# Two W_out tiles in the last head stage, three o tiles in a ring, weights in pieces, and the router one tile behind

## The chip, the core and the metric

The kernel is one program on one core of a Trainium2 chip. The metric is the device time of one execution in microseconds; the median of three executions is given, and one further execution was profiled. TensorE does the matmuls (its records split into weight load, PEld, and matmul, PE), VectorE (DVE), ScalarE (ACT) and GpSimd (POOL) the rest; SyncE (SP) issues nearly all DMAs, in the order of its queue. Engines are tied by semaphores that only count up.

## The reference

One layer over T = 2048 tokens of width D = 512, in float32:

```python
mixed = silu(causal_conv(hidden @ W_qkv, 4 taps))       # q, k, v: 16 heads of 128
beta, g = sigmoid(hidden @ W_b), -exp(A_log) * softplus(hidden @ W_a + dt_bias)
o = gated_delta_rule(l2norm(q) * 128**-0.5, l2norm(k), v, g, beta)   # a scan over tokens
o = rmsnorm(o * silu(hidden @ W_z)) * norm_weight
x = layernorm(hidden + o.reshape(T, 2048) @ W_out)
s = x @ w_router.T                                      # 8 experts, the best two
y = sum over the two of softmax(top2(s)) * (silu(x @ gate_e) * (x @ up_e)) @ down_e
return layernorm(x + y)
```

## The kernel before

**Head stages.** The 16 heads are worked in NG = 4 groups of 4, the tokens in NB = 4 blocks of 512, so there are NS = 16 stages, group by group. A stage takes four chunks of 128 tokens through the delta rule: transposes of k, q and v (`KT`, `VT`), Gram products (`GR`), a triangular solve by blocks (`GATHER`, `B`, `ZB`, `ZT`, then `W0`, `Z0`, `W1`, `Z1`, `W2`, `Z2`), the state recursion (`KS`, `Y`, `KY`), and the norm and transpose of the output (`G`, `OT`), which is stored to `oT_d`, tile by tile. Between these steps TensorE does the projections of the next stage (`f`, a quarter of a 128-column tile each; `P` marks a tile's end) and VectorE the convolution (`c`). One list, `ORDER`, written out by hand, sets the order for all engines; each engine and SP's queue takes its own part of each step. `stage_steps(s)` turns it into steps. A group's weights lie in `W` (four kinds, q, k, v and z, of 1 MB each), and in the next to last block of a group SP loads each kind anew as soon as its last projection tile is through (`LAST_OF`, line 539). The blocks of x lie in `xb[0]` and `xb[1]`.

In the last stage (s = 15) no projections are left. SP loads W_out into `W` in one 4 MB transfer (line 508) and the output tile 0 (128 tokens, 16 heads, 1 MB) into `oin0` (line 511), which held the gates z. TensorE does W_out of tile 0 into `bank[0]` in the places of the projections behind `KS.0`: one head for an `f`, 16 in all (`OP`, line 568). Eight of these places lie ahead of `W0.0`, eight behind it. A head is a matmul of 128 x 128 by 128 x 512, recorded as two instructions.

**Router.** Another block of the program follows, and starts when all stores of the heads have landed. SP loads x tile 0, o tile 1, x tile 1, a table of zeros, nine constants, all gate, up and down weights of the experts (`wgu`, 6.3 MB, and `wd`, 3.1 MB, by their shapes; lines 1051 and 1052), and then, tile by tile, the o tile two ahead, x, and the store of the normed tile. TensorE waits for the constants, does W_out of tile 1 (`op`, line 1095), and then loops over the 16 tiles i: transposes of normed tile i (1105), half of W_out of tile i + 2, scores of tile i (1113), the other half, counts of tile i (1120, 1121). Two o tiles and two PSUM banks alternate. VectorE does `ln1` (add, statistics, norm; lines 1305 to 1297), `router` (ranks, 1312 on) and `slot` (1344 on), in the order `router(i)`, `slot(i)`, `ln1(i + 2)`. GpSimd takes the power of the variance (1239) and scatters the token numbers to their slots (1248), two scatters a tile. After the last tile come the table of expert tiles, the gathers, 39 expert tiles (1152, 1172), and the second norm.

Semaphores the text speaks of: `e_op` counts finished W_out tiles (it starts at 1), `w_s` the adds, `w_x1` the normed tiles, `w_sel` the choices, `pe_p` the projection tiles, `d_st` the stores to `oT_d`.

Of the kernel before, what the change touches and what calls it, by code (L numbers as in the profile page):

```python
# [11 lines left out]
P = 128  # L12
T, D = 2048, 512
H, HG = 16, 4
NG = H // HG
# [77 lines left out]
def stage_steps(s):  # L93
# [36 lines left out]
    chained = steps.index(("KS", 0))  # L130
    heads = iter(range(H))
    rest = []
    for n, step in enumerate(steps):
        if step[0] == "f" and n > chained:
            h = next(heads, None)
            if h is not None:
                rest.append(("OP", h))
        elif step[0] not in ("f", "P", "c", "S", "SC", "SEG", "GB"):
            rest.append(step)
    return rest + [("OP", h) for h in heads] + [("G", NC - 1), ("OT", NC - 1)]  # L140


def build(nc, xT, x_tok, w_qkvz, w_ba, conv_w, dt_b, a_log, norm_w, w_out, w_r, w_gu, w_dn, m_le,
# [11 lines left out]
    with ExitStack() as keep:  # L155
# [8 lines left out]
        m_wo, m_o0, e_op = sem("m_wo"), sem("m_o0"), sem("e_op")  # L164
        bank = [keep.enter_context(nc.psum_tensor(f"bank{i}", [P, 512], F32)) for i in range(8)]
        with ExitStack() as heads:
            pj = Projections(nc, heads, sem, bank, W, xb, oin0, d_w, d_x)
            with ExitStack() as ctx:
# [3 lines left out]
                        m_half, m_pow, m_eye, m_after, oT_d, ub_d, zb_d, g_d, pj, w_out, oin0, m_wo, m_o0, e_op)  # L172
        with ExitStack() as ctx:
            build_moe(nc, ctx, sem, bank, ident, x_tok, W, xb, oin0, m_o0, e_op, w_r, w_gu, w_dn, m_tri,
                      m_lt, m_ones, m_cap, m_tile, m_slot, m_tok, m_zero, oT_d, out)
# [258 lines left out]
def build_heads(nc, ctx, sem, bank, gates, ident, xT, w_qkvz, norm_w, m_half,  # L434
                m_pow, m_eye, m_after, oT_d, ub_d, zb_d, g_d, pj, w_out, oin0, m_wo, m_o0, e_op):
# [57 lines left out]
    with nc.Block() as block:  # L493
        @block.sync
        def _(sp):
# [3 lines left out]

            def stage(s):  # L500
# [51 lines left out]
        def _(pe):  # L552
            def stage(s):
                n0 = s * NC
                kq = qk[s % 2]
                for step, *a in stage_steps(s):
# [6 lines left out]
                    elif step == "OP":  # L563
                        if a[0] == 0:
                            pe.wait_ge(m_wo, 16)
                            pe.wait_ge(m_o0, 16)
                            pe.wait_ge(a_p, NS * NTILE)
                        mm = nc.tensor.matmul(bank[0][:, :], oin0[:, a[0], :], W[:, a[0] // KD, a[0] % KD, :],
                                              start=a[0] == 0, stop=a[0] == H - 1)
                        if a[0] == H - 1:  # L570
# [930 lines left out]
```

## Time and profile before

| | us |
|---|---|
| median of three runs | 2306.91 (2304.88 to 2311.85) |
| the profiled execution | 2308.95 |
| its span, first to last instruction | 2307.1 |
| TensorE matmul busy (share of the span) | 2118.8 (92%) |
| VectorE busy | 1390.9 (60%) |
| ScalarE busy | 1107.5 (48%) |
| GpSimd busy | 522.5 (23%) |
| mean granted TensorE clock | 0.957 of full |

Times in the rows below count from the start of the span. A busy share is a mean over stages with different limits; what a change in one stretch is worth is read in that stretch, from what its engines wait for. In a timeline, neighbouring instructions of one line are merged ("x16"), and brackets give the engine's idle time before them and what ended it. A matmul's end is modelled: successive records overlap by a fraction of a microsecond.

### The profile page before, as it was taken

Reading aid. Unit: us, or ns where it says so; the run is one execution under the profiler, and the core shown is the slowest. Engines: PE = TensorE matmul, PEld = TensorE weight load, DVE = VectorE, ACT = ScalarE, POOL = GpSimd, SP = SyncE. Lnnn points to the kernel's source line nnn. Section 1 sums busy time; section 2 is a strip of 40 time slices with the busy share of each in tenths; the row PEclk is TensorE's granted clock in tenths of the full one; section 3 lists DMA queues with packets and bytes.
Section 4 is the critical chain, followed back from the end, with each engine's and each line's share of the span. In section 5 each row is a group of like instructions: output and inputs, shape, how many; then the busy total and the mean of one; then the engine's idle time right before and its main releaser. Section 6 shows DMA issues by size and latency. Waiting matters only on the chain. (4 is left out here: it accounts for less than half of the span.)

```text
span 2307.1 us, 47062 instructions
## 1 busy us (share of the span) xinstructions
PE 2118.8 (92%) x17478; PEld 1309.8 (57%) x17478; DVE 1390.9 (60%) x3487; ACT 1107.5 (48%) x3660; POOL 522.5 (23%) x546
## 2 busy tenths in 40 slices
PE   8899999999999999999999999999964999869970
PEld 5456666665756566565756666575651555435540
DVE  2577676867777677767777786767641333412227
ACT  3557565665757566574756666575620000012210
POOL 0013121221303122130413122130320111111126
PEclk8999998999999999999999999999986999979995
DMA  3202021201101130210113020110307232123336
GB/s 153 61 11 59 14 74 47 78 21 46 57 11 58 45 97 16 56 47 20 56 47 97 12 60 21 46 38 11 115 15 260 83 110 102 45 69 101 103 102 202
DMA packets 128049, 153.64 MB, mean 67 GB/s; under 512 B 83232, under 2 KB 88992, under 8 KB 121072
## 3 DMA queue, kind: packets, MB, share of 16 engines
q1 hardware_dynamic: 121120, 132.00, 18.4%
q0 software_dynamic: 6704, 18.64, 2.7%
q8 instruction: 142, 2.33, 0.4%
q14 instruction: 83, 0.68, 0.1%
HBM read 110.86 MB, written 39.80 MB: 65 GB/s over the span
## 5 line engine op out<-in xcount | busy, mean ns | idle before, releaser
L217 PE MATMUL bank<-xb,W 128*128 128x512 f32 x1536 | 737.5, 605 | 8.0 <-DMA W<-in_w_qkvz 8.0
L251 DVE SCALAR_TENSOR_TENSOR acc<-raw,cw,acc 128x512 f32<-128x512 f32 x576 | 449.8, 783 | 67.7 <-ACT acc L240 58.5
L217 PEld LDWEIGHTS bank<-xb,W 128*128 128x128 f32 x1536 | 270.4, 191 | 226.5 <-issue 210.1
L1095 PE MATMUL bank<-W,oin 128*128 128x512 f32 x480 | 217.6, 607 | 28.4 <-DMA oin<-oT_d 16.8
L220 PE MATMUL bank<-W,xb 128*128 128x512 f32 x512 | 242.1, 602 | 0.0
L1095 PEld LDWEIGHTS bank<-W,oin 128*128 128x128 f32 x480 | 91.0, 195 | 133.3 <-issue 104.3
L949 POOL TENSOR_TENSOR o<-o,oin 128x512 f32<-128x512 f32 x32 | 44.3, 1383 | 507.7 <-DVE o L916 507.7
L949 POOL TENSOR_TENSOR o<-o,zs 128x512 f32<-128x512 f32 x32 | 43.7, 1367 | 488.0 <-DVE o L916 488.0
L237 ACT COPY hist<-bank 128x3 f32<-128x3 f32 x192 | 31.4, 164 | 243.7 <-PE bank L217 241.9
L220 PEld LDWEIGHTS bank<-W,xb 128*128 128x128 f32 x512 | 93.1, 191 | 96.2 <-issue 94.2
L240 ACT ACTIVATE acc<-bank,cw 128x512 f32<-128x512 f32 x192 | 135.5, 705 | 0.0
L604 PE MATMUL bank<-qk 128*128 128x256 f32 x512 | 123.3, 384 | 0.9 <-DVE UP L839 0.9
L1152 PE MATMUL bank<-wgu,xb 128*128 x312 | 116.2, 496 | 1.5 <-ACT xb L1212 1.5
L839 DVE SCALAR_TENSOR_TENSOR UP<-bank,ak,UP 128x256 f32<-128x256 f32 x256 | 105.9, 476 | 13.7 <-PE bank L604 13.7
L239 ACT COPY raw<-bank 128x512 f32<-128x512 f32 x192 | 113.9, 593 | 0.0
L604 PEld LDWEIGHTS bank<-qk 128*128 128x128 f32 x512 | 96.0, 193 | 26.1 <-issue 13.9
L765 ACT ACTIVATE qse<-bank,gates 128x128 f32<-128x128 f32 x256 | 73.0, 368 | 66.1 <-PE bank L680 66.1
L812 DVE TENSOR_TENSOR_SCAN gb<-gb,apart 128x128 f32<-128x128 f32 x256 | 98.0, 448 | 3.8 <-DMA apart<-in_m_after 3.7
L903 DVE SCALAR_TENSOR_TENSOR r<-bank,gates,vh 128x128 f32<-128x128 f32 x256 | 72.0, 344 | 44.1 <-PE bank L676 44.1
L937 POOL TENSOR_TENSOR pw<-n2e,powe 128x4 f32<-128x4 f32 x64 | 64.5, 1008 | 139.4 <-DVE n2e L817 138.0
L772 ACT COPY y<-bank 128x512 f32<-128x512 f32 x64 | 37.6, 587 | 117.2 <-PE bank L687 117.2
L861 DVE TENSOR_TENSOR tmp<-Zb,Ub 128x1 f32<-128x1 f32 (+14 forms) x240 | 72.1, 300 | 31.2 <-DMA Ub<-ub_d 16.5
(197 smaller groups left out, 3819.0 us busy)
## 6 DMA issues: line engine op xcount, KB each, us to landing
xb<-in_xT SPq DMA_DIRECT2D x16, 1024.0 KB, 6.0
W<-in_w_qkvz SPq DMA_DIRECT2D x16, 1024.0 KB, 5.3
gb<-g_d SPq DMA_DIRECT2D x16, 1024.0 KB, 8.5
oT_d<-oT SPq DMA_DIRECT2D x64, 256.0 KB, 2.4
oin<-oT_d SPq DMA_DIRECT2D x16, 1024.0 KB, 4.9
yg_d<-xb SPq DMA_DIRECT2D x39, 256.0 KB, 2.5
wgu<-in_w_gu SPq DMA_DIRECT2D x1, 6144.0 KB, 18.5
W<-in_w_out SPq DMA_DIRECT2D x1, 4096.0 KB, 13.9
```

What stands on the lines that cost most here:

```text
L217: mm = self.nc.tensor.matmul(b[:, :], self.W[:, u // HG, k, (u % HG) * P:(u % HG + 1) * P], x[:, k, :], start=k == 0, stop=k == KD - 1)
L220: mm = self.nc.tensor.matmul(b[:, :], x[:, k, u * P:(u + 1) * P], self.W[:, 3, k, :], start=k == 0, stop=k == KD - 1)
L239: self.nc.scalar.copy(rw[:, TAPS - 1:], b[:, :])
L240: self.nc.scalar.activation(ac[:, :], b[:, :], ACT.Copy, scale=self.cw[:, n // NB, u * TAPS + 3:u * TAPS + 4]).then_inc(self.a_p, 1)
L251: self.nc.vector.scalar_tensor_tensor(ac[:, :], rw[:, tap:tap + BT], self.cw[:, n // NB, u * TAPS + tap:u * TAPS + tap + 1], ac[:, :], ALU ...
L604: mm = nc.tensor.matmul(bank[4 + hp][:, (h % 2) * 2 * P:(h % 2 + 1) * 2 * P], kq[:, h, 0, tok], kq[:, h, :, tok], start=True, stop=True)
L765: ins = nc.scalar.activation(qse[:, h, :], bank[3][:, h * P:(h + 1) * P], ACT.Copy, scale=gates[:, s, Q_EG, c * HG + h:c * HG + h + 1])
L812: ins = nc.vector.tensor_tensor_scan(line, line, apart[:, :], BEFORE, ALU.add, ALU.mult)
L839: ins = nc.vector.scalar_tensor_tensor(UP[:, c, h, :, :], bank[4 + hp][:, (h % 2) * 2 * P:(h % 2 + 1) * 2 * P].rearrange("p (u i) -> p u i ...
L949: nc.gpsimd.tensor_tensor(of, of, zs[s % 2][:, c, :], ALU.mult).then_inc(p_u, 1)
L1095: mm = nc.tensor.matmul(bO[i % 2][:, :], oin[i % 2][:, h, :], wo[:, h, :], start=h == 0, stop=h == H - 1)
L1152: mm = nc.tensor.matmul(bGU[s % 2][:, 0:2 * FF], xgT[s % 2][:, k, :], wgu[:, bass.ds(e, 1), k, :].rearrange("p a n -> p (a n)"), start=k = ...
```

## The change

- W_out is loaded in four pieces, one per kind of weights, in stage 14, each as soon as the last projections of its kind are through; it waits on four semaphores instead of one.
- The o tiles form a ring of three: `xb[0]`, `xb[1]` and `oin0`. Tiles 0, 1 and 2 are loaded at the start of the last stage. The buffer `oin1` is gone, and the router uses `bank[5]` as a third PSUM bank for W_out.
- The last stage does W_out of tiles 0 and 1: all 16 heads of tile 0 ahead of `KS.0`, eight heads of tile 1 in the places behind `KS.0` (they are used up ahead of `W0.0`), and eight at the end of the stage, ahead of the last `G` and `OT`.
- The router block begins with W_out of tile 2, with the transposes, scores and counts of tiles 0 and 1 between its heads. From then on, beside W_out of tile i + 1, TensorE takes the counts of tile i - 1 and the transposes of tile i in the middle and the scores of tile i at the end.
- The experts' weights are loaded one expert at a time, in the first eight rounds of SP's loop, each behind the o tile three ahead.
- VectorE takes `ln1(i + 1)` ahead of `router(i)` and `slot(i)`; GpSimd takes the power for tile i + 1 ahead of the scatters of tile i.

The core of the diff:

```diff
     # stage_steps, last stage
+    out = [("OP", t, h) for t in range(2) for h in range(H)]
+    early, middle, late = out[:H], out[H:H + H // 2], out[H + H // 2:]
     rest = []
+    for step in steps:
+        if step == ("KS", 0):
+            rest += early
+            early = []
+        if step[0] == "f" and not early and middle:
+            rest.append(middle.pop(0))
         elif step[0] not in ("f", "P", "c", "S", "SC", "SEG", "GB"):
             rest.append(step)
-    return rest + [("OP", h) for h in heads] + [("G", NC - 1), ("OT", NC - 1)]
+    return rest + middle + late + [("G", NC - 1), ("OT", NC - 1)]
...
     # build_heads, SP
+            def load_o(t):
+                n = (NG - 1) * NTT + t
+                sp.wait_ge(d_st[n % 2], (n // 2 + 1) * 16)
+                sp.dma_start(oin[t], oT_d[t]).then_inc(m_o[t], 16)
...
                 if s + 1 == NS:
                     sp.wait_ge(pe_p, NS * NTILE)
-                    sp.dma_start(W[:, :, :, :].rearrange("p j k n -> p (j k) n"), w_out).then_inc(m_wo, 16)
-                    sp.wait_ge(d_st[0], ((NG - 1) * NTT // 2 + 1) * 16)
+                    load_o(0)
+                    load_o(1)
                     sp.wait_ge(p_u, s * NC)
-                    sp.dma_start(oin0[:, :, :], oT_d[0]).then_inc(m_o0, 16)
+                    load_o(2)
...
-                    if step == "P" and a[0] in LAST_OF and tb == NB - 2 and g + 1 < NG:
+                    if step == "P" and a[0] in LAST_OF and tb == NB - 2:
                         j = LAST_OF.index(a[0])
                         sp.wait_ge(pe_p, (s + 1) * NTILE + a[0] + 1)
-                        sp.dma_start(W[:, j, :, :], w_qkvz[g + 1, j]).then_inc(d_w[j], 16)
+                        if g + 1 < NG:
+                            sp.dma_start(W[:, j, :, :], w_qkvz[g + 1, j]).then_inc(d_w[j], 16)
+                        else:
+                            sp.dma_start(W[:, j, :, :], w_out[:, j * KD:(j + 1) * KD, :]).then_inc(m_wo[j], 16)
...
     # build_moe, SP
-            sp.dma_start(oin[1][:, :, :], oT_d[1]).then_inc(m_o[1], 16)
...
-            sp.dma_start(wgu[:, :, :, :], w_gu).then_inc(m_wgu, 16)
-            sp.dma_start(wd[0:FH, :, :, :], w_dn).then_inc(m_wd, 16)
             for i in range(NTT):
+                if i + 3 < NTT:
+                    sp.wait_ge(e_op, i + 2)
+                    sp.dma_start(oin[i % 3], oT_d[i + 3]).then_inc(m_o[i % 3], 16)
+                if i < E_:
+                    sp.dma_start(wgu[:, i, :, :], w_gu[:, i, :, :]).then_inc(m_wgu, 16)
+                    sp.dma_start(wd[0:FH, i, :, :], w_dn[:, i, :, :]).then_inc(m_wd, 16)
                 if i + 2 < NTT:
-                    sp.wait_ge(e_op, i + 2)
-                    sp.dma_start(oin[i % 2][:, :, :], oT_d[i + 2]).then_inc(m_o[i % 2], 16)
...
     # build_moe, TensorE
-            op(1, range(0, H))
-            for i in range(NTT - 2):
+            op(2, range(0, 6))
+            x_transposed(0)
+            op(2, range(6, 8))
+            scores(0)
+            op(2, range(8, 12))
+            counts(0)
+            x_transposed(1)
+            op(2, range(12, 14))
+            scores(1)
+            op(2, range(14, H))
+            for i in range(2, NTT):
+                if i + 1 < NTT:
+                    op(i + 1, range(0, H // 2))
+                counts(i - 1)
                 x_transposed(i)
-                op(i + 2, range(0, H // 2))
+                if i + 1 < NTT:
+                    op(i + 1, range(H // 2, H))
                 scores(i)
-                op(i + 2, range(H // 2, H))
-                counts(i)
-            for i in (NTT - 2, NTT - 1):
-                x_transposed(i)
-                scores(i)
-            for i in (NTT - 2, NTT - 1):
-                counts(i)
+            counts(NTT - 1)
...
     # build_moe, VectorE (and GpSimd alike with rs)
             for i in range(NTT):
+                if 2 <= i + 1 < NTT:
+                    ln1(i + 1)
                 router(i)
                 slot(i)
-                if i + 2 < NTT:
-                    ln1(i + 2)
```

## Rows read from the trace of the kernel before

**Rows 1.** Windows: stretch, its length, busy time and instructions of each engine, clock, DMA.
```profile
1664.00:1688.50 24.50, 8.56 (x32) 4.38 (x30) 10.73 (x39) 1.14 (x4) 0.00 (x0) 0.77 0.14 22
...
1688.50:1713.00 24.50, 24.17 (x512) 16.98 (x513) 9.10 (x28) 8.55 (x32) 4.52 (x5) 0.88 0.01 3
```
**Rows 2.** Timeline of TensorE, last head stage: start, duration, instructions, idle before.
```profile
1663.74 1.05 PE L676 MATMUL bank<-S,qk 128*128 128x128 f32 x8
...
1665.53 7.03 PE L568 MATMUL bank<-W,oin 128*128 128x512 f32 x16
1688.64 1.08 PE L616 MATMUL bank<-G,UP 32*32 32x32 f32 x64 [16.09 <-DVE G L869]
...
1712.16 1.05 PE L700 MATMUL bank<-y,kd 128*128 128x128 f32 x8
...
1730.83 1.06 PE L704 MATMUL bank<-y,UP 128*128 128x128 f32 x8
1737.80 1.12 PE L715 MATMUL bank<-ident,o 128*128 128x128 f32 x4 [5.92 <-POOL o L958]
```
**Rows 3.** Timeline of TensorE, router block.
```profile
1750.55 16.66 PE L1095 MATMUL bank<-W,oin 128*128 128x512 f32 x32 [11.63 <-DMA tokid<-in_m_tok]
...
1784.40 9.93 PE L1095 MATMUL bank<-W,oin 128*128 128x512 f32 x16 [16.76 <-DMA oin<-oT_d]
...
1802.29 0.63 PE L1105 MATMUL bank<-ident,x 128*128 128x128 f32 x4
1802.76 7.03 PE L1095 MATMUL bank<-W,oin 128*128 128x512 f32 x16
1809.63 0.95 PE L1113 MATMUL bank<-wr,x1T 128*128 128x8 f32 x8
...
1817.75 0.63 PE L1105 MATMUL bank<-ident,x 128*128 128x128 f32 x4
...
2002.94 0.28 PE L1120 MATMUL bank<-sel,lt 128*128 128x8 f32 x2
```
**Rows 4.** Timeline of all engines, from the last norm to the last scatters.
```profile
2004.98 0.69 DVE L1305 TENSOR_TENSOR s<-bank,xin 128x512 f32<-128x512 f32 x1
...
2008.36 1.00 PE L1105 MATMUL bank<-ident,x 128*128 128x128 f32 x4 [2.69 <-DVE x L1297]
...
2010.04 1.88 PE L1113 MATMUL bank<-wr,x1T 128*128 128x8 f32 x8 [0.68 <-ACT x1T L1202]
...
2014.31 0.17 DVE L1312 COPY sc<-bank 128x8 f32<-128x8 f32 x1
...
2015.96 0.60 PE L1120 MATMUL bank<-sel,lt 128*128 128x8 f32 x2 [3.20 <-DVE sel L1329]
...
2018.36 0.96 POOL L1248 DMA_INDIRECT tok_d<-tokid,slots  x1 [1.90 <-DVE slots L1353]
```
**Rows 5.** Windows, gate load to gate load: stages 2 and 10, then stage 14.
```profile
306.20:416.20 110.00, 107.25 (x993) 68.40 (x992) 75.47 (x176) 64.67 (x219) 25.00 (x26) 0.94 0.22 67
...
1134.60:1237.20 102.60, 101.36 (x993) 64.72 (x992) 75.38 (x176) 64.70 (x220) 25.02 (x26) 1.00 0.25 72
1544.00:1646.00 102.00, 100.81 (x993) 64.58 (x992) 75.50 (x176) 63.84 (x218) 24.40 (x26) 1.00 0.12 31
```
**Rows 6.** The page's DMA issues: tensors, count, KB each, median us to landing.
```profile
W<-in_w_qkvz SPq DMA_DIRECT2D x16, 1024.0 KB, 5.3
...
oin<-oT_d SPq DMA_DIRECT2D x16, 1024.0 KB, 4.9
```
**Rows 7.** Timeline of SP's queue: start and duration of an issue.
```profile
1644.50 0.43 SPq L508 DMA_DIRECT2D W<-in_w_out  x1
...
1748.55 0.43 SPq L1050 DMA_DIRECT2D tokid<-in_m_tok  x1
```
**Rows 8.** Timeline of VectorE, last head stage: it takes up the state product.
```profile
1680.86 1.11 DVE L903 SCALAR_TENSOR_TENSOR r<-bank,gates,vh 128x128 f32<-128x128 f32 x4
```
**Rows 9.** Windows: the instructions of line 568 (W_out) alone, during the solve.
```profile
1688.50:1713.00 24.50, 10.05 (x16) 2.80 (x16) 0.88 0.01 3
```

More of the change, by code:

```diff
@@ L163, in build @@
         d_x = [sem(f"h_dx{j}") for j in range(2)]
-        m_wo, m_o0, e_op = sem("m_wo"), sem("m_o0"), sem("e_op")
+        oin = [*(x[:, :, :].rearrange("p k (h i) -> p (k h) i", i=P) for x in xb), oin0[:, :, :]]
+        m_wo, m_o, e_op = [sem(f"m_wo{j}") for j in range(4)], [sem(f"m_o{j}") for j in range(3)], sem("e_op")
         bank = [keep.enter_context(nc.psum_tensor(f"bank{i}", [P, 512], F32)) for i in range(8)]
@@ L563, in stage @@
                     elif step == "OP":
-                        if a[0] == 0:
-                            pe.wait_ge(m_wo, 16)
-                            pe.wait_ge(m_o0, 16)
+                        t, h = a
+                        if h == 0:
+                            pe.wait_ge(m_o[t], 16)
                             pe.wait_ge(a_p, NS * NTILE)
-                        mm = nc.tensor.matmul(bank[0][:, :], oin0[:, a[0], :], W[:, a[0] // KD, a[0] % KD, :],
-                                              start=a[0] == 0, stop=a[0] == H - 1)
-                        if a[0] == H - 1:
+                        if t == 0 and h % KD == 0:
+                            pe.wait_ge(m_wo[h // KD], 16)
+                        mm = nc.tensor.matmul(bank[t][:, :], oin[t][:, h, :], W[:, h // KD, h % KD, :],
+                                              start=h == 0, stop=h == H - 1)
+                        if h == H - 1:
                             mm.then_inc(e_op, 1)
@@ L962, in _, with build_moe @@
                 stage(s)
-def build_moe(nc, ctx, sem, bank, ident, x_tok, W, xb, oin0, m_o0, e_op, w_r, w_gu, w_dn, m_tri,
+def build_moe(nc, ctx, sem, bank, ident, x_tok, W, xb, oin, m_o, e_op, w_r, w_gu, w_dn, m_tri,
               m_lt, m_ones, m_cap, m_tile, m_slot, m_tok, m_zero, oT_d, out):
@@ L1035, in build_moe @@
     q_r, q_init = sem("q_rstd"), sem("q_init")
-    bO, bX, bR, bC = bank[0:2], bank[2], bank[3], bank[4]
+    bO, bX, bR, bC = (*bank[0:2], bank[5]), bank[2], bank[3], bank[4]
     bGU, bXg, bHT, bY = bank[5:7], (bank[2], bank[7]), bank[3:5], bank[0:2]
@@ L1090, in op @@
                 if heads.start == 0:
-                    pe.wait_ge(m_o[i % 2], (i // 2 + 1) * 16)
-                    if i >= 2:
-                        pe.wait_ge(w_s, i - 1)
+                    pe.wait_ge(m_o[i % 3], (i // 3 + 1) * 16)
+                    if i >= 3:
+                        pe.wait_ge(w_s, i - 2)
                 for h in heads:
-                    mm = nc.tensor.matmul(bO[i % 2][:, :], oin[i % 2][:, h, :], wo[:, h, :],
+                    mm = nc.tensor.matmul(bO[i % 3][:, :], oin[i % 3][:, h, :], wo[:, h, :],
                                           start=h == 0, stop=h == H - 1)
@@ L1304, in ln1 @@
                 dve.wait_ge(m_x[i % 2], (i // 2 + 1) * 16)
-                nc.vector.tensor_tensor(s1[:, :], bO[i % 2][:, :], xin[i % 2][:, :], ALU.add).then_inc(w_s, 1)
+                nc.vector.tensor_tensor(s1[:, :], bO[i % 3][:, :], xin[i % 2][:, :], ALU.add).then_inc(w_s, 1)
                 dve.wait_ge(w_s, i + 1)
```

23 lines of the change are left out of this document (7 added, 16 removed).

## The prediction

> **What bounds the kernel now.** I read the chain of waits first, then the timeline of TensorE from the end of the head stages, then that of the other engines where TensorE stands still. Until 1664 us the head stages keep TensorE full and the change leaves them alone but for one. From there to the experts three stretches set the end.
>
> The first is the last head stage. The windows [rows 1] show TensorE busy for 8.56 of the 24.5 us up to 1688.5, then for 24.17 of the next 24.5. The timeline [rows 2] says why: after the state product of chunk 0 and eight heads of W_out it has no work until the transpose on VectorE releases it, 16.09 us later. VectorE waits there for the gather, the base-block elimination and the scatter of the triangular solve, not for TensorE. Then the solve runs packed with the other eight heads of W_out between its steps. At the end TensorE idles 5.92 us before the last transpose.
>
> The second is the start of the router. TensorE waits 11.63 us for the nine constants, does W_out of tile 1 in 16.66 us (the first matmuls at half clock), and then waits 16.76 us for o tile 2, whose load stands in the queue behind 9.2 MB of expert weights [rows 3]. After that the 14 tiles left follow at a period of 1817.75 - 1802.29 = 15.46 us, with W_out for most of it (half a tile 1809.63 - 1802.76 = 6.87 us) and no idle row between: TensorE's own work.
>
> The third is the tail. W_out is done at 2002.94 [rows 3]; the last scatter of slots starts at 2018.36 [rows 4], 15.42 us of vector chain, transposes and counts one after the other. Everything later (table, expert tiles, second norm) is not touched.
>
> **The change, part by part.**
>
> *W_out in pieces, during the stage before the last.* Each piece goes out when the last projection of its kind is through, in the same places of SP's queue where three earlier stages (the next to last block of each group) reload W. So the price can be read: those stages against the one that is changed now, from gate load to gate load [rows 5]: 102.60 and 110.00 us against 102.00. The new wait for projection tile 3 stands in SP's queue ahead of the gather of the triangular blocks; the gather and all behind it go out later, and TensorE then waits for the transposed blocks, which it did not in the unloaded stages. Bounds 0.6 and 8.0 us. The 110.00 has a mean granted clock of 0.94, the 102.60 one of 1.00. I take +1.0, near the lower, since the change itself brings the late gather and not the slow clock. The pieces land in about 5.3 us each, o tiles in 4.9 us [rows 6]; the o loads go out about where W_out did, at 1644.5 [rows 7]. What the first head needs is the last piece and o tile 0: 1644.5 + 5.3 + 4.9, at the latest 1655, ahead of the need at 1663.74. No wait; the other two tiles are wanted later still.
>
> *Sixteen heads moved ahead of the state product, eight behind it.* TensorE is free at 1663.74. Two half tiles are 13.74, the state products last to 1665.53 - 1663.74 = 1.79 more, eight heads 6.87: 1686.1, against 1688.64 when the transposed blocks come [rows 2, 3]. It fits with 2.5 us to spare, so costs nothing; the idle wait hides it. Without that cover it would cost its 13.7 us in full. The state product gets later by 13.7 us; VectorE takes it up at 1680.86 [rows 8], and it is there from about 1678.5.
>
> *Eight heads taken out of the solve.* Between 1688.5 and 1713 these heads hold TensorE for 10.05 us [rows 9], and in that stretch it is busy for 24.17 of 24.5 us [rows 1]. So they lie on the path, unless another chain follows close behind. What comes next is the copies on ScalarE and VectorE between the solve's steps, busy 8.55 and 9.10 us of the 24.5. Bounds 0 and 10.05. I take -8.0: the vector chain fills part of the gaps, and on the other side TensorE will have been working until about 1686 and begin the solve at full clock (2.4 GHz), where now it begins it at half (1.2 GHz) after the long idle time.
>
> *Eight heads added at the end.* From 1730.83 + 1.06 = 1731.89 they run 6.87 us, to 1738.8; the last transpose could go at 1737.80 [rows 2]. They fill the 5.92 us and overhang by 1.0. Cost +1.0; without the gap, 6.9.
>
> *One o load less at the start of the router block.* The constants' issues are 0.43 us each and the last of them starts at 1748.55, TensorE at 1750.55 [rows 3, 7]. One issue fewer is -0.4. Bounds 0, and 2 us if the 1 MB tile in front had slowed the constants too.
>
> *The front of the router.* W_out of tile 1 is gone and so is the wait for o tile 2: it is there before the block starts. The next tiles: tile 3 is loaded ahead of any weights, tile 4 behind 1.15 MB of them, an eighth of what stood ahead before, and is wanted a tile and a half later. From then on a load goes out when its buffer is free, with two tiles of 15.46 us before it is needed, against 4.9 us of landing. The 16 weight pieces are 16 issues of 0.43 us in a queue that otherwise waits for the norm, two a tile; the third bank only loosens a wait that no row shows. Both cost nothing under the 15.46 us, and 0.9 us a tile if SP ever became what TensorE waits for. TensorE's time from its start S: the first tile 16.66 (cold, as now), its groups of transposes, scores and counts 15.46 - 2 x 6.87 = 1.72, a second transposes and scores at most 0.63 + 0.95 = 1.58; then 13 tiles at 15.46 = 200.98; less the last scores 0.95. W_out is done at S + 220.0. Now it is 2002.94 - 1750.55 = 252.4. That is -32.4. Bounds: -29, if one more cold restart (9.93 against 6.87 us for half a tile [rows 3]) comes in, and -34, if the 1.58 disappears behind W_out.
>
> *The router one tile behind.* In TensorE's queue the counts of the tile before now stand in the middle of the next W_out, and W_out's second half is queued behind their wait; the table and the scatter wait for that in turn. VectorE does the norm of the new tile (2004.98 to 2008.36, 3.4 us) and then the ranks of the old one (2014.31 to 2015.96, 1.65 us) [rows 4]: 5.0 us after W_out's end. TensorE comes to the counts 0.8 + 6.87 us after it. Cover 2.6 us, cost nothing. GpSimd now takes the norm's power before the scatter; it is off the path.
>
> *The tail.* After the last W_out: norm 3.4, ranks 1.65: counts at +5.1; their two matmuls of 0.60 overlap, 1.0; then transposes to scores' end 2010.04 + 1.88 - 2008.36 = 3.56, so +9.7; from there to the scatter 2018.36 - 2014.31 = 4.05 [rows 4]: +13.7 against 15.42. That is -1.7; bounds -3 and 0.
>
> Sum: +1.0 - 8.0 + 1.0 - 0.4 - 32.4 - 1.7 = -40.5 us. The profiled execution took 2308.95 us (its span 2307.1 and 1.85 around it), so 2268.4; it lies 2.0 above the median of the runs, so 2266.4, which I give as 2266.
>
> **The rivals.**
>
> *The clock falls in the last two stages.* Without wide matmuls between its steps the solve is small matmuls with waits; if TensorE goes to 1.2 GHz there, what the missing heads save is spent. For it: the stage with 110.00 us, where the reload's wait was followed by a clock of 0.94. Against it: the other reload stage at 1.00 [rows 5]. Price: the reload at 8.0 instead of 1.0, or the solve saving 2 and not 8: 2272 to 2279, middle 2274. The Trainium skill, "TensorE: Matmul & The Clock Gate", section "HAM oscillation — how this bites in real kernels", says that waits between short bursts send the clock back to half, so that each burst starts cold. By that rule the rival is the likely case; the trace shows it for one reload of the two in the rows.
>
> *The heads in the solve were under cover.* ScalarE's copy chain holds the solve as long as TensorE did. Then only 0 to 2 of the 8.0 come: 2272 to 2274. For it: ScalarE has to clear its squares before each copy of y. Against it: the 24.17 us [rows 1].
>
> *The fill does not fit.* 24 heads ahead of the solve at half clock take twice their 20.6 us, less the 2.5 to spare: the solve is late by up to 18 us, 2270 to 2284. For it: an o tile or a piece that lands late. Against it: full clock on the eight heads that stand there now (7.03 us for eight [rows 2]).
>
> *The counts hold W_out (slower).* If the norm and ranks of two tiles took more than TensorE's cover, each of the 13 tiles would wait, with W_out queued behind. To lose the 41 us, the wait must be 3.1 us a tile, so the chain 5.0 + 2.6 + 3.1 = 10.7 us after W_out's end, twice what the rows give. Time from there: above 2307.
>
> *The rest does not notice.* The gain comes back in the expert tiles, because something other than the table releases them: then near 2306. Nothing shows it; the gathers wait for the scatters.
>
> **How the numbers follow.** Forecast, all as summed with one or two us of play: 0.55 (2260 to 2270). Clock falls 0.20, heads under cover 0.12, fill does not fit 0.06, experts do not notice 0.02, counts hold 0.03; 0.02 for what I did not see. 0.3% is 7 us, about what runs of this kernel can tell from no change. Faster by more than that: 0.94; within: 0.03; slower: 0.03. For 8 in 10 the range must take in the clock and the cover, so up to 2279, and below the forecast's own end by the bounds of front and tail: 2258.
>
> **What would show it.** Right: no idle row of 16 us before the solve's first matmul; 24 heads ahead of it; the router's first W_out row some 8 us after the block's start with no wait for o behind it; 13 equal periods of 15.46; about 14 us from W_out's end to the last scatter. Wrong: a granted clock at half between the transpose and the first y; a wait of TensorE on the choice or the norm within W_out; a stage before the last of 105 us or more; a gap at the last transpose wider than now.

## The result, and the profile after

The changed kernel takes 2275.02 us (median of 4 runs, 2271.04 to 2288.28) against 2309.38 for the kernel before in the same series: a ratio of 0.9864, with an interval of 0.9839 to 0.9889. 2266 was forecast, with 2258 to 2279 as the range. The profiled execution took 2272.6 us with a span of 2270.8, 36.3 less than the span before (2307.1).

Stretch by stretch, from one marker row of the profile to the same row in the other profile (the gate load is SP's, the scatter GpSimd's, the others are TensorE's; the qk product is the Gram product `GR`; KY.1 is the second state update, KY.3 the last, each in the last stage):

| stretch | before | after | change | forecast |
|---|---|---|---|---|
| start to gate load of stage 14 | 1543.99 | 1540.33 | -3.66 | 0 |
| gate load to the last qk product of stage 15 | 117.92 | 122.93 | +5.01 | +1.0 |
| from there to the solve's first matmul | 26.73 | 26.82 | +0.09 | 0 |
| solve's first matmul to KY.1 | 23.52 | 21.01 | -2.51 | -8.0 |
| KY.1 to the second product of KY.3 | 18.67 | 18.76 | +0.09 | 0 |
| from there to the last transpose | 6.97 | 7.76 | +0.79 | +1.0 |
| last transpose to the router's first W_out | 12.75 | 12.26 | -0.49 | -0.4 |
| front of the router, to W_out's end | 252.39 | 218.76 | -33.63 | -32.4 |
| W_out's end to the last tile's scatter | 15.42 | 13.70 | -1.72 | -1.7 |
| the rest | 288.74 | 288.47 | -0.27 | 0 |

The first line isn't the change's: stage 2, untouched by it, took 110.00 us at a mean clock of 0.94 in the profile of before [rows 5] and 104.39 at 1.00 in this one, and it takes either value in other runs of the same code:

```profile
306.53:410.92 104.39, 101.42 (x993) 64.78 (x992) 75.34 (x176) 64.65 (x219) 24.98 (x26) 1.00 0.23 70
```

Without it the change is worth -32.6 and not -40.5, profile against profile. Two terms are missed, both in the last two head stages; the router came out as worked out.

The timeline of TensorE after, with stage 14's solve, the last stage, the router and its end:

```profile
1591.12 0.79 PE L628 MATMUL bank<-G,UP 32*32 32x32 f32 x64 [0.98 <-DVE G L881]
...
1595.37 0.18 PE L640 MATMUL bank<-WL,G 32*32 32x32 f32 x1 [1.88 <-issue]
...
1680.60 7.03 PE L580 MATMUL bank<-W,xb 128*128 128x512 f32 x16
1690.08 0.74 PE L628 MATMUL bank<-G,UP 32*32 32x32 f32 x64 [2.45 <-DVE G L881]
...
1693.94 0.27 PE L637 MATMUL bank<-G,WL 32*32 32x32 f32 x3 [2.00 <-issue]
...
1711.09 1.16 PE L712 MATMUL bank<-y,kd 128*128 128x128 f32 x8
...
1729.85 1.06 PE L716 MATMUL bank<-y,UP 128*128 128x128 f32 x8
1730.74 7.03 PE L580 MATMUL bank<-W,xb 128*128 128x512 f32 x16
1737.61 0.60 PE L727 MATMUL bank<-ident,o 128*128 128x128 f32 x4
1749.87 7.16 PE L1106 MATMUL bank<-W,oin 128*128 128x512 f32 x12 [11.66 <-DMA tokid<-in_m_tok]
...
1775.74 0.63 PE L1116 MATMUL bank<-ident,x 128*128 128x128 f32 x4
...
1791.20 0.63 PE L1116 MATMUL bank<-ident,x 128*128 128x128 f32 x4
...
1968.63 0.95 PE L1124 MATMUL bank<-wr,x1T 128*128 128x8 f32 x8
```

It answers [rows 2, 3]. The wait of 16.09 us ahead of the solve is down to 2.45: 24 heads fit. In the router there is no wait for o, and the period is 1791.20 - 1775.74 = 15.46. The wait for the constants (11.66) is as it was. Two gaps of 1.88 and 2.00 us stand within runs of 32x32 matmuls, with no releaser ("issue": TensorE waited for nothing that the profile shows); in the kernel before the first was 1.01 and the second wasn't there. The last scatter, on GpSimd's timeline, answers [rows 4]:

```profile
1982.33 0.96 POOL L1268 DMA_INDIRECT tok_d<-tokid,slots  x1 [4.00 <-DVE slots L1371]
```

SP's queue in stage 14 (gate load, first piece of W_out, store of the triangular blocks and the load behind it, gather), after and then before:

```profile
1540.33 0.37 SPq L522 DMA_DIRECT2D gb<-g_d  x1
...
1565.21 0.33 SPq L549 DMA_DIRECT2D W<-in_w_out  x1
1565.64 3.85 SPq L527 DMA_DIRECT2D ub_d<-UP  x8
1571.98 0.34 SPq L533 DMA_DIRECT2D Ub<-ub_d  x1
...
1584.85 3.76 SPq L541 DMA_DIRECT2D G<-zb_d  x8
1588.65 0.45 SPq L549 DMA_DIRECT2D W<-in_w_out  x1
```

```profile
1543.99 0.37 SPq L515 DMA_DIRECT2D gb<-g_d  x1
...
1565.51 3.75 SPq L520 DMA_DIRECT2D ub_d<-UP  x8
1570.51 0.34 SPq L526 DMA_DIRECT2D Ub<-ub_d  x1
...
1583.39 3.76 SPq L534 DMA_DIRECT2D G<-zb_d  x8
```

The gather starts 44.5 us behind the gate load; before it was 1583.39 - 1543.99 = 39.4. Of the 5.1 us, 3.8 are the store's: it goes out 25.3 us behind the gate load, right behind the piece and its wait, where it was 21.5. The other 1.3 lie between the store and the load behind it (6.3 us instead of 5.0), while the piece is in flight. The windows after (columns as in [rows 1]): gate load to last qk product, the heads ahead of the solve, the solve to KY.1, and the middle of it alone:

```profile
1540.33:1663.26 122.93, 116.31 (x1060) 75.98 (x1058) 86.88 (x206) 75.31 (x291) 32.94 (x35) 0.96 0.26 85
...
1663.50:1690.00 26.50, 24.14 (x72) 12.11 (x71) 12.63 (x43) 1.14 (x4) 0.00 (x0) 1.00 0.13 20
...
1690.08:1711.09 21.01, 17.98 (x489) 16.44 (x489) 8.23 (x25) 7.01 (x27) 2.69 (x4) 0.68 0.01 3
...
1692.50:1705.00 12.50, 10.47 (x190) 9.59 (x191) 4.41 (x14) 3.65 (x12) 0.00 (x0) 0.50 0.01 3
```

and the first of these stretches in the kernel before:

```profile
1543.99:1661.91 117.92, 113.15 (x1059) 74.70 (x1057) 86.92 (x206) 74.99 (x291) 32.98 (x35) 0.99 0.22 71
```

The column to read is the clock's: the heads ran at 1.00 up to the solve, and from 2.5 us into it at the latest the clock is at half (1.2 GHz) for 12.5 us, with no heads there. In stage 14 it is 0.96 where it was 0.99.

### The profile page after: what moved, and what is told of

Same layout as the page of the kernel before. It is cut to its first block and busy times, and to the rows that moved or that the text cites. A ratio compares the mean times of both kernels' runs of the same rounds, so it can differ in the third digit from the quotient of the medians.

```text
span 2270.8 us, 47080 instructions
## 1 busy us (share of the span) xinstructions
PE 2113.9 (93%) x17478; PEld 1309.5 (58%) x17478; DVE 1390.6 (61%) x3487; ACT 1107.0 (49%) x3660; POOL 523.0 (23%) x546
## 3 DMA queue, kind: packets, MB, share of 16 engines
q0 software_dynamic: 6704, 18.64, 2.9%
## 5 line engine op out<-in xcount | busy, mean ns | idle before, releaser
L222 PE MATMUL bank<-W,xb 128*128 128x512 f32 x512 | 242.5, 603 | 0.0
L222 PEld LDWEIGHTS bank<-W,xb 128*128 128x128 f32 x512 | 93.3, 192 | 96.3 <-issue 94.3
L1106 PE MATMUL bank<-W,xb 128*128 128x512 f32 x288 | 127.2, 595 | 0.0
L1106 PEld LDWEIGHTS bank<-W,xb 128*128 128x128 f32 x288 | 53.5, 190 | 60.7 <-issue 60.7
```

Of the source, the lines that this page charges most:

```text
L222: mm = self.nc.tensor.matmul(b[:, :], x[:, k, u * P:(u + 1) * P], self.W[:, 3, k, :], start=k == 0, stop=k == KD - 1)
L1106: mm = nc.tensor.matmul(bO[i % 3][:, :], oin[i % 3][:, h, :], wo[:, h, :], start=h == 0, stop=h == H - 1)
```

## The experiments

Each ratio is to the kernel before on the same chip. The letters of the theories hold within neighbouring experiments only. Sums of whole times hide changes of 2 us, since stage 2 alone moves by 6, so stretches are read.

**Heads back in the solve.** The second eight heads of tile 1 between the solve's steps, none at the end.

```
-    early, middle, late = out[:H], out[H:H + H // 2], out[H + H // 2:]
+    early, middle, late = out[:H], out[H:], []
```

> The changed kernel with the last eight heads of tile 1 in the projections' places of the solve again, none at the end of the stage. Measured from the first W0 to the second KY of the last stage; the changed kernel has 21.0 us there, the kernel before 23.5. Theory A (without wide matmuls TensorE's stream of small ones runs dry for some 2 us and its clock then falls to 1.2 GHz): the granted clock stays at 1.00 over the whole solve, no gap of TensorE over 1 us, 18 to 22 us there, and 0.8 us less at the last transpose; in all 0 to 4 us faster than the change. Rival B (the chain on VectorE and ScalarE holds the solve, the heads only add): 21.0 + 6.9 = 28 us there, in all 6 us slower than the change.

Ratio 0.9885 (0.9839 to 0.9932). From the solve's first matmul to KY.1 22.65 us, 6.97 at the end. That is a little over theory A's 22 and far from rival B's 28: eight heads, 6.87 us of matmuls, cost only 1.6 more than none. Theory A's clock of 1.00 isn't met. With a mean clock of 0.92 it is at half for 2 x 0.08 x 22.65 = 3.6 us, in the changed kernel for 2 x 0.32 x 21.01 = 13.4. There is no issue gap. By the ratio this kernel isn't told from the changed one.

**Two heads behind the second step of the solve**, six at the end.

```
+        if step == ("W0", 1):
+            rest += late[:2]
+            late = late[2:]
```

> The changed kernel with two of the last eight heads moved from the end of the stage to right behind the second W0. Theory A (the dry stream behind W0 sets off the slow clock): two heads of 0.86 us cover it, no gap of TensorE over 1 us and no clock of 0.50 between the first W0 and the first Y; 16 to 18 us from W0 to the second KY instead of 21.0, six heads fit into the gap at the last transpose (0.8 us less); in all 4 to 6 us faster than the change. Rival C (the clock falls because small matmuls alone don't keep it up, whatever the gap): half clock again from about 3 us behind W0, 21 to 23 us there; in all between 1 us faster and 1 us slower.

Ratio 0.9865 (0.9826 to 0.9905); 21.60 us. The issue gap is gone, but the price of 16 to 18 isn't met: the clock is at half from the first matmul, recovers behind the heads, and falls again in the 64x64 steps (mean 0.76). So the gap isn't needed for the fall.

**The reload alone**: the kernel before with W_out in four pieces in stage 14.

```
-                    sp.dma_start(W[:, :, :, :].rearrange("p j k n -> p (j k) n"), w_out).then_inc(m_wo, 16)
-                    if step == "P" and a[0] in LAST_OF and tb == NB - 2 and g + 1 < NG:
+                    if step == "P" and a[0] in LAST_OF and tb == NB - 2:
...
+                        if g + 1 < NG:
+                            sp.dma_start(W[:, j, :, :], w_qkvz[g + 1, j]).then_inc(d_w[j], 16)
+                        else:
+                            sp.dma_start(W[:, j, :, :], w_out[:, j * KD:(j + 1) * KD, :]).then_inc(m_wo, 16)
```

> The kernel before with one part of the change alone: W_out in four pieces during the stage before the last. By the prediction the first W0 of the last stage comes 1.0 us later than in the kernel before (bounds 0.6 and 8.0), after a wait for the transposed blocks of about 1 us in the stage before the last; the profile of the whole change shows 1.4. If the 1.4 comes from the moved heads instead, W0 comes at the same time as before, within 0.3 us, and stage 14 is 102 us long.

One run: 2322.69 us, beside a median of 2313.17 for before. Gate load to last qk product, in the windows:

```profile
1548.86:1675.74 126.88, 120.49 (x1059) 79.30 (x1058) 86.82 (x206) 75.47 (x291) 33.03 (x35) 0.92 0.21 66
```

9.0 us more than before, at a clock of 0.92, and so beyond the upper bound of 8.0: the reload by itself can cost even more than in the changed kernel. There is the same wait of 1.00 us for the blocks and the same issue gap, 1.86; the clock stays at half for some 17 us behind it, in the changed kernel for some 7.

**o tiles first**: the kernel before with the two weight transfers behind the load of o tile 2.

```
-            sp.dma_start(wgu[:, :, :, :], w_gu).then_inc(m_wgu, 16)
-            sp.dma_start(wd[0:FH, :, :, :], w_dn).then_inc(m_wd, 16)
             for i in range(NTT):
                 if i + 2 < NTT:
                     sp.wait_ge(e_op, i + 2)
                     sp.dma_start(oin[i % 2][:, :, :], oT_d[i + 2]).then_inc(m_o[i % 2], 16)
+                if i == 0:
+                    sp.dma_start(wgu[:, :, :, :], w_gu).then_inc(m_wgu, 16)
+                    sp.dma_start(wd[0:FH, :, :, :], w_dn).then_inc(m_wd, 16)
+                if i + 2 < NTT:
```

> The kernel before with two lines moved: the experts' weights, still in two transfers, go out behind o tile 2 instead of ahead of it. If the order of SP's queue alone held the router's second tile: the 16.8 us wait goes and the cold half tile behind it (2.9 us), 17 to 20 us faster than the kernel before. Rival (a third o tile is needed): o tile 3 now stands behind the same 9.2 MB, and the wait comes back one tile later; 0 to 4 us faster.

Ratio 0.9947 (0.9921 to 0.9974). TensorE's timeline:

```profile
1750.11 15.85 PE L1097 MATMUL bank<-W,oin 128*128 128x512 f32 x32 [12.35 <-DMA tokid<-in_m_tok]
...
1787.22 9.19 PE L1097 MATMUL bank<-W,oin 128*128 128x512 f32 x16 [5.37 <-DMA oin<-oT_d]
...
1989.56 0.28 PE L1122 MATMUL bank<-sel,lt 128*128 128x8 f32 x2
```

The front takes 239.45 against 252.39: 12.9 less, between the rival's 0 to 4 and the expected 17 to 20. The wait of 16.76 is gone, but o tile 3 now comes behind the weights, 5.37 us late and with a cold restart. Order alone isn't enough.

**Both first pieces late.** In the four stages that reload W (2, 6, 10, 14) pieces 0 and 1 go out behind the store of the stage's first o.

```
+PIECE_AFTER = [("OT", 0), ("OT", 0), ("P", LAST_OF[2]), ("P", LAST_OF[3])]
...
-                    if step == "P" and a[0] in LAST_OF and tb == NB - 2:
-                        j = LAST_OF.index(a[0])
-                        sp.wait_ge(pe_p, (s + 1) * NTILE + a[0] + 1)
...
+                    for j in range(4):
+                        if (step, *a)[:2] != PIECE_AFTER[j] or tb != NB - 2:
+                            continue
+                        sp.wait_ge(pe_p, (s + 1) * NTILE + LAST_OF[j] + 1)
```

> The changed kernel, but in the four stages that reload W (2, 6, 10 and 14) the first two pieces go out behind the store of the first o of the stage, some 45 us later, and no longer ahead of the gather. Theory A, the price of a reload comes from the gather: the wait for projection tile 3 stands ahead of it in SP's queue, it goes out 44.5 to 45 us after the gate load instead of 39.4 to 39.8, TensorE waits about 1.0 us for the blocks, and the clock falls. Then the gather is back at 39.4 to 40 us, the 1 us wait is gone, stage 14 takes 117.9 us from gate load to the last qk product (changed kernel 122.93), and stages 2, 6 and 10 take 102.3 to 102.7 (now 104.4 to 110.4, 104.3 to 105.9, 102.6 to 103.2): 6 to 12 us in all, 2263 to 2269 against the changed kernel's 2275 in its own series, ratio to the kernel before 0.979 to 0.985. Theory B, the transfers themselves or something else in these stages brings the clock down: the stages stay at 104 or more and the time within 3 us of the changed kernel's.

2265.53 us, ratio 0.9803 (0.9778 to 0.9828), below the changed kernel's interval (0.9839 to 0.9889). SP's queue and the window of stage 14:

```profile
1538.00 0.37 SPq L523 DMA_DIRECT2D gb<-g_d  x1
...
1577.43 3.75 SPq L542 DMA_DIRECT2D G<-zb_d  x8
1621.16 0.34 SPq L547 DMA_DIRECT2D oT_d<-oT  x1
1621.55 2.35 SPq L556 DMA_DIRECT2D W<-in_w_out  x3
```

```profile
1538.00:1655.68 117.68, 112.96 (x1059) 74.84 (x1058) 86.93 (x206) 75.07 (x291) 32.99 (x35) 0.99 0.28 89
```

The gather is back at 39.4 us, the wait for it is gone, the gap is 1.02, and the stretch takes 117.68 again, with the same bytes loaded. Stages 2, 6 and 10 take 102.9, 102.7 and 101.6 (changed kernel 104.4, 104.6, 103.1).

**Only piece 0 late**: `PIECE_AFTER[1]` is `("P", LAST_OF[1])`, so 1 MB lands during the solve.

> As the one before it, but only the first piece is moved; the second still goes out right behind the gather, so 1 MB lands while the solve of that stage runs. Theory A1, the late gather alone is the cause: as the one before it, all reload stages at 102.3 to 102.7 and stage 14 at 117.9. Theory A2, the 1 MB in flight keeps instructions from TensorE: the gather is at 39.4 to 40, but the gap without a releaser in the small matmuls of stage 14 stays at 1.8 to 2.1 us (1.0 without a load), the clock falls to half behind it, and stage 14 stays at 120 or more.

Ratio 0.9814 (0.9787 to 0.9841), and the same stretch:

```profile
1537.65:1655.57 117.92, 113.15 (x1060) 74.79 (x1058) 86.95 (x206) 75.00 (x291) 32.95 (x35) 0.99 0.29 88
```

The gap is 1.01. The 1 MB in flight during the solve costs nothing in this stretch, and the place of piece 0 ahead of the gather is the whole price there.

**Three more heads ahead of the solve**, five at the end, pieces as in the changed kernel.

```
+        if step == ("W0", 0):
+            middle, late = middle + late[:3], late[3:]
+            rest += middle
+            middle = []
```

> The changed kernel with three more heads of tile 1 (2.58 us) ahead of the solve's first matmul, where TensorE waits 2.45 us, and five at the end. Theory C, the wait ahead of the solve is what brings the clock to half in it: no wait of over 0.3 us, a clock of 1.00 in the 15 us behind the first matmul, and from it to the second state update 15 to 17 us (changed kernel 21.01, at half clock for 13.5 us of it); with the overhang at the end gone (7.76 back to 6.97), 5 us faster than the changed kernel in the last stage. Theory D, the run of small matmuls alone is enough, with its gap of 2.0 us without a releaser: the gap is there, the clock falls behind it all the same, 20 to 21.5 us.

Ratio 0.9856 (0.9824 to 0.9888). TensorE's timeline, then windows of the solve:

```profile
1686.77 9.61 PE L584 MATMUL bank<-W,xb 128*128 128x512 f32 x22
1696.38 0.74 PE L632 MATMUL bank<-G,UP 32*32 32x32 f32 x64
...
1700.34 0.22 PE L644 MATMUL bank<-WL,G 32*32 32x32 f32 x2 [2.17 <-issue]
...
1717.57 1.16 PE L716 MATMUL bank<-y,kd 128*128 128x128 f32 x8
```

```profile
1696.40:1701.40 5.00, 2.60 (x217) 2.27 (x219) 1.23 (x5) 1.95 (x7) 0.00 (x0) 1.00 0.01 3
1701.40:1712.50 11.10, 10.66 (x151) 9.63 (x148) 4.56 (x14) 2.19 (x7) 0.00 (x0) 0.54 0.01 3
```

No wait ahead, and yet the clock falls between 5 and 6 us into the solve, behind the gap: 21.19 us. The wait of 2.45 isn't needed for the fall; with it, in the changed kernel, the clock was at half as early as 2 us in, as the gap began. The overhang at the end is gone (6.98).

**The same, with one head behind each of the first two steps**, three at the end.

```
+        if step in (("W0", 0), ("W0", 1)):
+            rest.append(late.pop(0))
```

> As the one before it, with two of the last five heads behind the first two steps of the solve, one behind each, and three at the end. Theory C: a clock of 1.00, 1.7 us more than the one before it for the two heads: 17 to 18.7 us from the first matmul to the second state update. Theory D: the heads fill the gap (the kernels with heads in the solve had none of 2 us), so the clock holds here and not in the one before it, again 17 to 18.7. Rival E, the later waits of the solve (0.4 and 0.2 us at the 64x64 step) bring it down by themselves: half clock from there, 20 us or more.

Ratio 0.984 (0.9824 to 0.9856).

```profile
1698.90:1707.50 8.60, 7.07 (x293) 4.78 (x292) 3.61 (x13) 3.55 (x12) 0.00 (x0) 1.00 0.02 4
1707.50:1713.50 6.00, 5.91 (x64) 5.40 (x63) 1.48 (x4) 0.59 (x1) 0.00 (x0) 0.52 0.01 3
```

The long issue gap is gone and the clock holds through the 32x32 steps; it falls in the 64x64 steps, with no more ahead of it than a wait of 0.38 us for VectorE and an issue gap of 0.63. 20.98 us: rival E.

**Both pieces late, three heads ahead, five between the solve's steps, none at the end.**

```
-    early, middle, late = out[:H], out[H:H + H // 2], out[H + H // 2:]
+    early, middle, late = out[:H], out[H:], []
...
+        if step == ("W0", 0):
+            rest += middle[:3]
+            middle = middle[3:]
```

> The kernel with both W pieces late, and in the last stage three more heads of tile 1 ahead of the solve's first matmul, the five left between the solve's steps, none at the end. The reload stages as in the kernel it starts from (102.3 to 102.9, stage 14 at 117.7 to 117.9). Theory D, TensorE's clock falls where the small matmuls run without wide ones between them: here it has wide ones on both sides and no wait ahead, so the clock holds at 1.00 as far as the heads reach; from the solve's first matmul to the second state update 17 to 19 us against 20.64 there, and 6.97 us at the end against 7.76: 3 to 4.5 us less, 2260 to 2264 in the series of the kernel it starts from. Rival: with five heads for six to eight gaps the clock falls behind the last of them, or the heads cost on the path what the clock gives: 20 to 21.5 us, within 1.5 us of the kernel it starts from.

Ratio 0.9802 (0.9783 to 0.9821). The solve to KY.1:

```profile
1686.03:1706.76 20.73, 18.63 (x498) 13.70 (x499) 8.17 (x25) 7.01 (x27) 2.69 (x4) 1.00 0.01 3
```

Full clock, and 20.73 us all the same: the rival's second half. What the clock gives, the five heads take. Stage 2 took 104.4 us in this profile, with the gather on time at 39.5: the clock fell there too, behind an issue gap of 1.33 us. The late gather isn't all that costs.

**Whole weights**: the changed kernel with the weights in two transfers behind o tile 3 (6.1 and 3.1 MB, at `i == 0` in the loop).

> The changed kernel with the expert weights in two whole transfers behind o tile 3, as many bytes ahead of o tile 4 as stood ahead of o tile 2 in the kernel before. In the kernel before, o tile 2 came 35 us after the weights' issue at about 1749; here o tile 4 goes out at 1753.4 behind them and TensorE wants it at 1783.9, so it lands at 1784 to 1788: a wait of 1 to 4 us and a start at half clock behind it, 2 to 7 us in all in the router block, nowhere else. Rival: three tiles in the ring are lead enough, no wait, the front at 218.8 us as in the changed kernel.

2298.46 us, ratio 0.9937 (0.9914 to 0.9959); the front takes 239.23 us, 20.5 more, where 2 to 7 were expected. VectorE's and TensorE's timelines:

```profile
1795.44 0.69 DVE L1323 TENSOR_TENSOR s<-bank,xin 128x512 f32<-128x512 f32 x1 [22.82 <-DMA xin<-in_x_tok]
```

```profile
1800.07 0.60 PE L1131 MATMUL bank<-sel,lt 128*128 128x8 f32 x2 [17.22 <-DVE sel L1347]
```

A wait of 17 us where 1 to 4 were expected, and in another place: not o tile 4 but the token tile for the norm, 256 KB behind the 9.2 MB. The counts wait for the norm, and W_out's second half for the counts. That is the mechanism of the rival "the counts hold W_out", for one tile, brought about by a late x. Whether x ahead of the whole weights would do as well as the pieces, no run shows.

**The router's old order**: `x_transposed(i)`, `op(i + 2)` in halves, `scores(i)`, `counts(i)`, and norm and power behind the scatter, as before; the rest as changed.

> The changed kernel with the router of the kernel before: W_out two tiles ahead, counts of a tile behind its own W_out, both last counts at the end, the norm and its power behind the scatter. The front is as in the changed kernel. The term for the tail says that from the end of W_out to the last scatter it takes 15.4 us again and not 13.7, so 1.7 more, and the periods of 15.46 stay; the total differs by less than the runs spread. Rival: the order also matters in the loop, a wait for the norm or the choice in each of the 13 periods: 0.5 us or more a tile.

Ratio 0.9866 (0.9843 to 0.9889). W_out's end on TensorE's timeline and the last tile's scatter on GpSimd's:

```profile
1973.65 0.28 PE L1131 MATMUL bank<-sel,lt 128*128 128x8 f32 x2
```

```profile
1989.18 0.95 POOL L1258 DMA_INDIRECT tok_d<-tokid,slots  x1 [1.92 <-DVE slots L1363]
```

15.53 us, against 13.70: the tail's term is right. From the last transpose (1740.97) to W_out's end it takes 232.68 against 231.02, since the first transposes of x now stand ahead of W_out and wait for the norm (14.21 us idle before them). One tile behind is worth 3.5 us, 1.7 of them at the start. The periods are 15.46 here too.

**Four heads at chosen steps**: both pieces late, three heads ahead, one head behind each of the first two steps, one behind the last 32x32 product, one between the 64x64 steps, one at the end.

```
+        if step in (("W0", 0), ("W0", 1), ("Z1", 1), ("W2", 1)):
+            rest.append(late.pop(0))
```

> The kernel with both W pieces late, three more heads ahead of the solve's first matmul, and four heads at chosen steps of its first half: behind the first two steps (where the stream otherwise runs dry for 1.3 to 2.2 us), behind the last 32x32 product of the inverse, and between the two 64x64 steps; one is left for the end. In stretches from the first solve matmul to the 64x64 step, to the first and to the second state update, other kernels took 6.56 with two heads and full clock, 4.77 with one head and full clock, and 6.97 with none and full clock. If the clock holds, the sum is 6.56 + 0.86 for the third head + 4.77 + 6.97 = 19.2 us, against 20.64 in the kernel it starts from and 20.73 with five heads spread: some 2 us faster than the kernel it starts from with the end back at 6.97. If the clock falls at or behind the 64x64 steps all the same, 6.5 and 7.9 stand in place of 4.8 and 7.0: 21 us or more, and what the heads' leaving saves can't be kept this way.

2260.01 us, before 2306.83, ratio 0.9806 (0.9792 to 0.9821). Timeline and window:

```profile
1678.58 0.45 PE L635 MATMUL bank<-G,UP 32*32 32x32 f32 x32
...
1685.47 1.14 PE L673 MATMUL bank<-ZT,UP 64*64 64x64 f32 x16
...
1690.68 1.16 PE L719 MATMUL bank<-y,kd 128*128 128x128 f32 x8 [0.29 <-ACT y L791]
...
1697.65 1.16 PE L719 MATMUL bank<-y,kd 128*128 128x128 f32 x8
```

```profile
1678.58:1697.65 19.07, 17.93 (x497) 13.56 (x497) 8.20 (x25) 7.01 (x27) 2.69 (x4) 1.00 0.01 3
```

19.07 us at full clock, the shortest of all; 19.2 was expected, though the parts differ (6.89 and 5.21 where 7.42 and 4.77 were put). The ratio doesn't tell this kernel from the others with late pieces; by the stretch it is 1.6 us better than the one with both pieces late (20.64) and the one with five heads spread (20.73).

## Why the prediction came out as it did

The range held, and the direction, but not by the case that was called likeliest: two of its terms failed, and both as the first rival said ("the clock falls in the last two stages", 2272 to 2279, chance 0.20). That stage 2 fell well in the profile after and badly in the one before is luck; without the 3.66 us of the first line the profiled execution would be 2276.3, still in the range. What was named there, the Trainium skill, "TensorE: Matmul & The Clock Gate", section "HAM oscillation — how this bites in real kernels", would have made this rival the likely case; the trace agrees as to the result (0.50 in the solve). But TensorE wasn't idle between bursts in the way that the Trainium skill draws there: in the kernel with three heads ahead of the solve and two behind its first steps the clock fell behind gaps of 0.38 and 0.63 us, in a stretch of small matmuls.

- **W_out in pieces, +1.0: wrong.** The failed step is "the change itself brings the late gather and not the slow clock". In stage 14 it brings both: the gather is 5.1 us late because piece 0 and its wait for projection tile 3 stand ahead of it; TensorE waits 1.0 us, the issue gap grows from 1.01 to 1.88, and the clock goes to half. The stretch took 120.7 to 126.9 us in eight profiles with the pieces in these places, and 117.2 to 118.0 in six with the first piece late or with none: +2.8 to +9.0, +5.0 in the changed kernel. Moving piece 0 alone brings it back. The price was read at stage 10 (102.60), and that was the wrong row: all reloads in these places make TensorE wait for the blocks (0.87 to 1.51 us in 38 stages of the 14 profiles), but stage 10 has no issue gap and its clock never fell, while stage 14 had a gap already before. Stages 1 to 14 of all profiles, counted (clock by windows of a microsecond, gaps by TensorE's timeline):

| gather | issue gap of 1 us or more | stages | clock fell to half |
|---|---|---|---|
| late | yes | 28 | 18 |
| late | no | 10 | 0 |
| on time | yes | 50 | 5 |
| on time | no | 108 | 0 |

  So the late gather and the gap go with the slow clock together; which of the two brings it down isn't shown. Stage 2 with its two values is the same: gather late and a gap of 1.5 to 1.8 us in all ten profiles with the old places, the clock at half for some 14 us in six of them, never in four.
- **Eight heads out of the solve, -8.0: mis-sized, -2.51.** The step that failed is that TensorE would "begin the solve at full clock" and so stay. It began at full clock and lost it. The bound of 10.05 us for these heads [rows 9] held clock time of its own: eight heads at full clock are 6.87. In three stretches (first matmul to 64x64 step, to the first and to the second state update; heads in brackets):

| kernel | first | second | third | sum | mean clock |
|---|---|---|---|---|---|
| before | 9.58 (4) | 4.78 (1) | 9.16 (3) | 23.52 | 0.88 |
| changed | 6.78 (0) | 6.33 (0) | 7.90 (0) | 21.01 | 0.68 |
| three ahead | 6.53 (0) | 6.53 (0) | 8.13 (0) | 21.19 | 0.76 |
| two behind the first steps | 6.56 (2) | 6.51 (0) | 7.91 (0) | 20.98 | 0.84 |
| five spread | 8.99 (4) | 4.77 (1) | 6.97 (0) | 20.73 | 1.00 |
| four placed | 6.89 (3) | 5.21 (1) | 6.97 (0) | 19.07 | 1.00 |

  At full clock the third stretch takes 6.97 without heads: they were on the path there (three heads 2.58, gain 2.19), so the rival that they lay under cover doesn't hold. In the changed kernel, with the clock at half for the first 2.4 us of it, it is 7.90. The second takes 4.77 with a head at full clock, so some 3.9 without, if that head is on the path as well; at half 6.33. The first is 4.6 us without the gap of 2.17 (6.53 - 2.17 = 4.4) or the two heads (6.56 - 1.72 = 4.8). By that a solve at full clock, with neither heads nor gap, would take 4.6 + 3.9 + 6.97 = 15.5, which is 23.52 - 8.0. That sum is put together from several kernels; none ran it. The missing 5.5 us are then, by estimate and but for 0.2, the gap (2.0) and the clock (2.4 in the second stretch, 0.9 in the third). Three heads nearly fit into the gap (6.89 against 6.53 to 6.78 with none), and with the one at the 64x64 steps the clock holds: so 4.5 of the 8 are had. Which of the two heads that this kernel has beyond the one with two behind the first steps holds it isn't shown; W's pieces lie elsewhere in it too.
- **The fill: right.** 24 heads, and 2.45 us to spare where 2.5 was said.
- **Eight heads at the end, +1.0: right** (+0.79). **One load less, -0.4: right** (-0.49).
- **Front, -32.4: right** (-33.63). The first tile with its transposes, scores and counts took 1768.51 - 1749.87 = 18.64 where 16.66 + 1.72 + 1.58 = 19.96 was put: the cold start cost 1.9 us (12 matmul records in 7.16, at full clock 5.27) and not the 2.9 that lie in the 16.66 (two half tiles are 13.74). The weights in pieces were costed at nothing because o had two tiles' lead; what the pieces save is the wait for x, which the prediction didn't look at (20.5 us, by the run with whole weights).
- **One tile behind, 0: right for the loop** (no wait, periods of 15.46), and 1.7 us better than that at the start; **the tail, -1.7: right** (-1.72).

What stays open: what the issue gap is. It wasn't there where a wide head stood behind each of the first two steps, it was 1.0 in an undisturbed stage 14, 1.9 to 2.2 there behind the wait, and 1.3 to 2.2 in the last stage where the 32x32 matmuls ran without wide ones at these steps. In the changed kernel a packet of instruction fetch went by between 1691 and 1692 us and the next between 1695 and 1696. That fits the supply of instructions and doesn't show it: in the kernel before such packets went by between 1690 and 1691 us and between 1694 and 1695, and there is no gap. No run changed the supply alone. The Trainium skill, "Runtime: NRT & Kernel Launch", section "Instruction fetch mechanics", calls the fetch mostly hidden, as instructions go out slower than they come; if the gap is fetch, this trace, with 2.00 us of it, differs.

## What to carry to other kernels

Before a wait is put into a DMA queue, look at what is queued behind it: a load that goes out at 1565 us and is used at 1665 delayed a gather that TensorE waits for, and with the clock the 1 us of wait became 3 to 9. Wide matmuls among small dependent ones aren't only a cost; count what the clock and the gaps take when they go, and try leaving three or four where the stream runs thin. When two rows for the same thing differ (102.60 and 110.00), find out in what they differ, and which of them the new place is like, before taking the better.

## What the runs showed that had not been expected

- Whole times of one kernel differ by up to 17 us between runs (2271.04 to 2288.28), and some of that may lie in stages that reload W: with the old places of the pieces stage 2 took 104.3 to 104.5 in four profiles and 110.0 to 110.4 in six, nothing between.
- TensorE's clock fell from full to half behind 5 us of small matmuls, busy for 2.60 of them, with no wait on another engine of 0.3 us or more, only the gap of 2.17 us. With five heads in the first 13 us, or four in the first 9, and no wait ahead, it was at 1.00 throughout, though a gap of 1.52 us lay between the five.
- Three wide heads (2.58 us) ran within a stretch of 32x32 matmuls and made it longer by only 0.1 to 0.4 us (6.89 against 6.53 to 6.78).
